# The last pass of a two-layer graph attention kernel, ended in two halves of row tiles

### What does this kernel compute?

```python
h = relu(layernorm(x)); x = x + gat0(h, inlayer2, adj)      # one head, 128 columns, leaky slope 0.01
h = relu(layernorm(x)); x = x + gat1(h, adj)                # two heads of 64 columns, leaky slope 0.2

# one head of gat1; x is 4096 x 128, adj 4096 x 4096 of 0 and 1
W1h, W2h, W3h = h @ W1.T + b1, h @ W2.T + b2, h @ W3.T + b3
s1, s2 = W1h . a[:, :64], W2h . a[:, 64:]
e = leaky_relu(s1[:, None] + s2[None, :], 0.2); e = where(adj == 1, e, -9e15)
out = softmax(e, axis=1) @ W3h
```

### What does the change do?

In the last pass, units 6 and 7 run for row tiles 0 to 3 and then for row tiles 4 to 7. VectorE's steps of the last pass run once for each half, on half of the elements each, and the last store is two stores of 128 KB. Apart from that, two VectorE instructions ahead of layer 2 are swapped.

```diff
-        def tensor_unit1(pe, p, hh, g, first):
+        def tensor_unit1(pe, p, hh, g, first, tiles=range(KW)):
...
-            for k in range(KW):
+            for k in tiles:
...
             for p in range(2 * NW):
-                for g in range(NG):
+                for g in range(NG if p < 2 * NW - 1 else NG - 2):
                     tensor_unit1(pe, p, head_of(p), g, p == 0)
+            for half in range(2):
+                for g in (NG - 2, NG - 1):
+                    tensor_unit1(pe, 2 * NW - 1, 1, g, False, range(4 * half, 4 * half + 4))
...
+        def vector_ending1(dve, half):
+
+            p, tiles = 2 * NW - 1, KW // 2
+            part, sums2 = slice(520 * half, 520 * half + 520), slice(260 * half, 260 * half + 260)
+            m = flat["acc"][:, part].rearrange("p (k z c) -> p k z c", z=2, c=65)
+            total = flat["sum"][:, sums2].rearrange("p (k c) -> p k c", c=65)
+            result = flat["out"][:, 256 * half:256 * half + 256].rearrange("p (k c) -> p k c", c=64)
+            share = rden[:, :, :].rearrange("p k h -> p (k h)")[:, tiles * half:tiles * half + tiles]
+            dve.wait_ge(L1["b_scaled"], 2 * p + half + 1)
+            nc.vector.tensor_tensor(flat["acc"][:, part].rearrange("p (b m c) -> p b m c", b=4, m=2), halves1(half)[0],
+                                    flat["low"][:, part].rearrange("p (b m c) -> p b m c", b=4, m=2),
+                                    ALU.add).then_inc(L1["banks_free"], 4)
+            dve.wait_ge(L1["banks_free"], KW * p + 4 * half + 4)
+            dve.wait_ge(L1["uv_ready"], p + 1)
+            nc.vector.tensor_tensor(m[:, :, 1, :], m[:, :, 1, :],
+                                    factor1[:, tiles * half:tiles * half + tiles].unsqueeze(2).broadcast_to([P, tiles, 65]),
+                                    ALU.mult).then_inc(L1["comb_done"], 1)
+            dve.wait_ge(L1["comb_done"], p + half + 1)
+            nc.vector.tensor_tensor(total, m[:, :, 1, :], m[:, :, 0, :], ALU.add).then_inc(L1["sum_done"], 1)
+            dve.wait_ge(L1["sum_done"], p + half + 1)
+            nc.vector.reciprocal(share, total[:, :, 64]).then_inc(L1["rden_done"], 1)
+            dve.wait_ge(L1["rden_done"], p + half + 1)
+            nc.vector.tensor_tensor(result, total[:, :, 0:64], share.unsqueeze(2).broadcast_to([P, tiles, 64]),
+                                    ALU.mult).then_inc(L1["fix_done"], 1)
+            dve.wait_ge(L1["fix_done"], p + half + 1)
+            xs = x[:, T - KW + tiles * half:T - KW + tiles * half + tiles, 64:128]
+            nc.vector.tensor_tensor(xs, xs, result, ALU.add).then_inc(L1["x_done"], 1)
...
-                    sp.dma_start(out_t[:, T - KW:T, 64:D], x[:, T - KW:T, 64:D]).then_inc(out_done, 16)
+                    for half in range(2):
+                        tiles = slice(T - KW + 4 * half, T - KW + 4 * half + 4)
+                        sp.wait_ge(L1["x_done"], p + half + 1)
+                        sp.dma_start(out_t[:, tiles, 64:D], x[:, tiles, 64:D]).then_inc(out_done, 16)
...
-                sp.wait_ge(out_done, 16 * (NW + 1))
+                sp.wait_ge(out_done, 16 * (NW + 2))
...
                 dve.wait_ge(fc_done, 1)
+                nc.vector.tensor_scalar(nfc[:, 0:KW, :], fc[:, 0:KW, :], -1.0, None, ALU.mult)
                 vector_rows(0, slice(0, KW))
-                nc.vector.tensor_scalar(nfc[:, 0:KW, :], fc[:, 0:KW, :], -1.0, None, ALU.mult)
...
-                last = 2 * NW - 1
-                vector_factors1(dve, last, NW - 1, 1)
-                for step in results1:
-                    step(dve, last, NW - 1, 1)
+                vector_factors1(dve, 2 * NW - 1, NW - 1, 1)
+                vector_ending1(dve, 0)
+                vector_ending1(dve, 1)
```

### Where does the old version spend its time?

The page is one execution under the profiler, slowest core; times in us unless marked ns, Lnnn a source line. Parts: engine busy times, 40 slices in busy tenths (PEclk is TensorE's granted clock), DMA queues, the critical chain, the costliest instruction groups (busy, mean ns, idle before and its releaser), DMA issues.

```text
span 553.7 us, 16173 instructions
## 1 busy us (share of the span) xinstructions
PE 523.9 (95%) x6489; PEld 478.3 (86%) x6489; DVE 492.6 (89%) x894; ACT 436.6 (79%) x631; POOL 22.8 (4%) x28
## 2 busy tenths in 40 slices
PE   5789999999999999999986999999999999999994
PEld 4558888888888888888874998999999999999994
DVE  4799999999999998989489989999999979799883
ACT  0769997786959594947279999999898979798840
POOL 1300001010101010010110000000000000000000
PEclk9879999999999999999997999999999999999998
DMA  8998589999999999996416553634535454736010
GB/s 272 317 378 253 173 323 404 354 355 319 407 350 399 344 396 339 393 340 260 172 41 208 176 169 120 197 129 160 173 128 192 148 180 154 229 115 192 3 40 21
DMA packets 73423, 129.09 MB, mean 233 GB/s; under 512 B 6616, under 2 KB 14488, under 8 KB 73368
## 3 DMA queue, kind: packets, MB, share of 16 engines
q1 hardware_dynamic: 68632, 125.95, 65.2%
q10 hardware_dynamic: 4736, 2.36, 1.6%
HBM read 109.38 MB, written 18.91 MB: 232 GB/s over the span
## 4 chain that ended last, share of the span: by engine, by line
PE 81%; ACT 6%; DVE 6%; issue 3%; DMA 2%; POOL 1%; SPq 0%; DVEq 0%; ACTq 0%; POOLq 0%
PE banks L436 41%; PE banks L465 36%; ACT sign L272 3%; PE banks L1589 1%; DMA b<-in_b 1%; ACT vals L1151 1%; ACT xy L839 1%; DVE mask L413 1%; PE banks L1658 1%; DMA edge<-f_rows 1%; DVE mask L417 1%; PE banks L430 1%; ACT sign L305 1%; POOL rstd L665 1%; DVE bst L636 1%
## 5 line engine op out<-in xcount | busy, mean ns | idle before, releaser
L436 PE MATMUL banks<-xy,mask 128*128 128x130 f16 x4096 | 244.3, 220 | 3.5 <-DVE mask L417 3.5
L436 PEld LDWEIGHTS banks<-xy,mask 128*128 128x128 fp8e4 x4096 | 241.5, 97 | 4.2 <-issue 2.8
L465 PE MATMUL banks<-xy,mask 128*128 128x258 f16 x2048 | 231.7, 274 | 3.6 <-DVE mask L373 2.1
L465 PEld LDWEIGHTS banks<-xy,mask 128*128 128x128 fp8e4 x2048 | 199.5, 98 | 35.1 <-issue 4.8
L305 ACT ACTIVATE sign<-edge,nfc 128x1024 int8<-128x1024 f32 x202 | 213.2, 1138 | 0.5 <-DMA edge<-f_rows 0.5
L272 ACT ACTIVATE sign<-f1bc,nfc 128x512 int8 (+1 forms) x256 | 160.5, 718 | 0.9 <-DVE flag L734 0.9
L355 DVE TENSOR_SCALAR edge<-raw 128x2048 uint8<-128x2048 int32 x64 | 77.9, 1220 | 0.2 <-issue 0.2
L496 ACT ACTIVATE tb<-banks,uvcur 128x258 f32<-128x258 f32 x32 | 15.2, 474 | 58.3 <-PE banks L465 58.3
L365 DVE SCALAR_TENSOR_TENSOR mask<-edge,sign 128x512 int32<-128x512 int32 x64 | 43.5, 680 | 2.6 <-ACT sign L272 1.6
L373 DVE SCALAR_TENSOR_TENSOR mask<-edge,mask 128x512 int32<-128x512 int32 x64 | 43.7, 683 | 0.1
L402 DVE TENSOR_SCALAR sign<-edge,nfc 128x1024 int8<-128x1024 f32 x54 | 40.0, 742 | 0.0
(11 more groups left out here) (148 smaller groups left out, 285.7 us busy)
## 6 DMA issues: line engine op xcount, KB each, us to landing
raw<-in_adjT SPq DMA_DIRECT2D x64, 1024.0 KB, 7.7
codes<-edge SPq DMA_DIRECT2D x64, 256.0 KB, 7.7
f1bc<-codes SPq DMA_DIRECT2D x32, 512.0 KB, 3.5
featT<-codes SPq DMA_DIRECT2D x32, 512.0 KB, 3.6
edge<-f_rows SPq DMA_DIRECT2D x8, 512.0 KB, 4.6
x<-in_x ACTq DMA_DIRECT2D x4, 512.0 KB, 11.0
featT<-in_inlayer2T SPq DMA_DIRECT2D x4, 512.0 KB, 7.8
result<-x SPq DMA_DIRECT2D x3, 512.0 KB, 5.2
```

The lines of the kernel that those rows point to most:

```text
L436: mm = nc.tensor.matmul(bank[k][:, 130 * kind:130 * kind + 130], mask1(g, kind)[:, c], v[:, G * g + j, hh, kind, :, :], start=False, stop= ...
L465: mm = nc.tensor.matmul(sums(L, k, 0)[kind], mask_of(L, g, kind, 0)[:, c], v[:, t, 0, kind, :, :], start=begin, stop=end)
```

### How long did it take before?

| | |
|---|---|
| median of 3 runs | 556.82 us |
| profiled execution: time, span | 555.58 us, 553.7 us |
| mean granted clock of TensorE | 0.981 |
| TensorE matmul busy | 523.9 us (95%) |
| VectorE busy | 492.6 us (89%) |
| ScalarE busy | 436.6 us (79%) |
| chain that ended last, by engine | PE 81%, ACT 6%, DVE 6% |

### Faster or slower?

New time over old: 0.9969, so close to no change.

The changed kernel takes 554.72 us (median of 9 runs, 554.18 to 556.41); the kernel before took 556.82 us in the 9 runs beside it (555.82 to 558.35). The ratio is 0.9969, with a 95% interval of 0.9955 to 0.9983: a gain of about 1.7 us, which the interval puts between 0.9 and 2.5 us.

A forecast was written before the change was run, and what follows sets the result against it. The prediction took TensorE to bound the kernel up to 546.12 us, with a serial tail behind it. Half steps (1.1 us) and the smaller store (0.6 us) summed to about 1.7 us off, giving 555.1 us, range 554.4 to 556.1.

The forecast's parts named there:

- Four half steps: Behind the last high part: four VectorE steps of 0.69 to 0.71 us become 0.43 us each, 1.1 us off the path.
- The store: At the kernel's end: the last store moved 1,040 packets in about 1.2 us; half of it takes 0.6 us less.
- The first half is over before the second begins: Row tiles 0 to 3, complete near 542.4 us, are finished near 545.8 us, before the second half's copy ends at 546.74.
- No price for the order: Last two units: reordered matmuls need the last mask near 540.5 us, it is finished at 537.19, so TensorE doesn't stall.
- none for the swap: Ahead of layer 2: ft_a comes about 0.1 us later, but its transpose starts 0.9 us after it: no cost.
- The chances: For the whole kernel: faster 0.50, within 0.3% 0.46, slower 0.04, with the gain right at 0.3%.

### Why was the prediction right?

The main cause of the gain is the serial tail behind the last matmul, which became 1.73 us shorter: 5.85 us instead of 7.58 us. Of that, 1.09 us is VectorE work that moved in front of the end of TensorE, and 0.64 us is the smaller last store. The prediction named the same cause and added up 1.1 us for four half-size VectorE steps and 0.6 us for the store, which gave 555.1 us; the kernel measured 554.72 us, a ratio of 0.9969.

**Four half steps, 1.1 us.** The prediction estimated 0.43 us for a step of 256 or 260 elements, between small steps of 0.16 to 0.18 us and the full ones, and the trace has 0.43 to 0.44 us, where the steps of 512 and 520 elements took 0.69 to 0.71 us. The Trainium skill (VectorE: DVE Perf Modes, section "The TRN2 errata — SBUF-src ops pay a fixed extra latency per instruction") gives (N + 151) / 0.96 ns for an fp32 `tensor_tensor` add of N elements, by which 260 elements are an estimated 428 ns and 520 elements 699 ns. The trace agrees, with 0.43 and 0.70 us, for the additions and the multiplications alike. The reciprocal of 4 values instead of 8 took 0.19 instead of 0.21 us: a step that small gains hardly anything from being halved.

**The store, 0.6 us.** From the last addition to the end of the span it took 2.36 us with 128 KB and 3.00 us with 256 KB. With the halves of the block end (the join, sum, reciprocal, division and addition to x) kept and the two stores made one, VectorE still ended 3.49 us after TensorE, but the store took 3.08 us and the kernel 556.16 us. Over all five traces it is 2.36 and 2.37 us for the smaller store, and 3.00, 3.08 and 3.08 us for the larger. The time from issue to landing was 2.0 us for 128 KB and 2.6 us for 256 KB. If it grows in a straight line with the size, about 1.4 us of it is fixed (2.0 - 0.6), and halving the store again would bring an estimated 0.3 us. The Trainium skill (DMA: Bandwidth & Descriptors, section "Anatomy of one DMA — SWDGE (gpsimd) path") describes a fixed part of about 2.0 us, mostly the wait for the write's receipt. Its fit is for GpSimd's path; this store is issued by SyncE, and the two sizes here fit a fixed part of 1.4 us.

**The first half is over before the second begins.** The prediction had its last step end about 0.3 us before TensorE; it ended 0.20 us before. That this came so close is in part luck: the steps that the prediction listed add up to 3.2 us from 542.4 us, which is 545.6 us and not the 545.8 us that it wrote, while the trace has 3.46 us with the short gaps between the steps. Nothing hung on it, as VectorE then waited 0.92 us for the second half. An early first half is what the new order of the matmuls is for, and it is a condition of the gain. With the matmuls put back into the old order and the block end still in halves, the first half was complete only 1.8 us before TensorE ended, VectorE was still at it when the second half came, and the last addition ended 4.35 us after TensorE instead of 3.49: the kernel took 556.79 us, a ratio of 0.9992 whose interval holds 1. The smaller store was still in that kernel.

**No price for the order, none for the swap.** The prediction held that TensorE would not stall, since the last mask was ready some 3 us ahead, and that the swap would not matter, since ft_a, the operand of a transpose ahead of layer 2, had 0.9 us of slack. The traces bear out both: TensorE has no gap up to its last matmul, and ft_a, written 0.08 us later against its reader, still had 0.83 us. With the order and the swap kept and the block end and store of before put back, the tail was 7.67 us and the ratio 0.9993; its interval (0.9978 to 1.0008) by itself would still allow a price of 0.4 us or a gain of 1.2 us. From the ScalarE copy behind that transpose to the last matmul, all five kernels took 263.5 to 263.7 us. The swap was not tried alone.

The chances were close to even between faster and no change, because the sum lay at 0.3%. The measured gain is 0.31%, and its interval (0.17% to 0.45%) leaves open on which side of 0.3% it lies. That the median fell by 2.1 us while the tails account for 1.73 us is within the spread of the runs, over 2 us for either kernel. So the 0.4 us between the predicted and the measured time say little about how good the forecast was; the tail, 1.7 us predicted and 1.73 us measured, says more.

### What carries over to other kernels?

Work behind the last matmul was worth its full time here, since nothing overlapped it. It can be cut without making anything faster: finish part of the output tiles earlier by reordering the accumulation, and run the steps that finish these tiles under the matmuls of the rest. Check two things first: that the inputs of the reordered work are there in time, and that those steps are over before the second part's data come, for an engine that still works on the first part gives the gain back (here 0.86 of the 1.09 us).

### What did the runs show of the hardware that was not expected?

The spread of single executions is larger than the whole gain, and in the five traced ones it arises before layer 2. The ScalarE copy behind the transpose ahead of layer 2 started at 282.13 us in the kernel with the block end and store of before put back, and at 284.84 us in the one with only the store put back, although both kernels are the same up to there; from there to the last matmul both needed 263.6 us. From 20 to 60 us the mean granted clock was 0.96 of full speed in the one and 0.87 in the other, and both showed 1.00 from 60 to 290 us. The clock alone doesn't order the runs: the kernel before had 0.87 as well, and its copy came at 282.51 us. What makes the difference stays open. So a gain of 0.3% at the end is read better in the tail of a trace than in the difference of two executions.
